# A fused attention, convolution and linear kernel: a new opening on TensorE, unit 1's edge additions moved to GpSimd, and a new order of calls for the first seven units

**Profile.** How to read it: one execution, slowest core, us unless ns; L and a number is a source line. 1 busy time by engine, 2 the same in 40 slices (tenths; PEclk the granted TensorE clock), 3 DMA queues, 4 the chain that set the end, 5 groups by cost and what they waited for, 6 DMA issues and landing times.

```text
span 431.2 us, 6643 instructions
## 1 busy us (share of the span) xinstructions
PE 411.4 (95%) x2149; PEld 347.8 (81%) x2149; DVE 357.6 (83%) x586; ACT 224.2 (52%) x471; POOL 352.3 (82%) x348
## 2 busy tenths in 40 slices
PE   5898699999999899999999999999999999999997
PEld 5797697787877787788888888888888888888886
DVE  2749988998989799899999889998989799993432
ACT  3436775617554734656556365647365465663700
POOL 6005879969998996999999989899989979999920
PEclk9579999999999999999999999999999999999999
DMA  8956959350486303494818191927165270816112
GB/s 282 418 209 234 363 175 413 132 168 8 151 318 200 124 5 123 135 394 132 327 30 294 31 354 38 309 114 240 80 225 196 61 263 19 304 29 245 51 50 99
DMA packets 22874, 79.13 MB, mean 184 GB/s; under 512 B 6056, under 2 KB 6696, under 8 KB 18856
## 3 DMA queue, kind: packets, MB, share of 16 engines
q1 hardware_dynamic: 22680, 78.32, 51.5%
q10 hardware_dynamic: 144, 0.13, 0.1%
HBM read 61.14 MB, written 17.30 MB: 182 GB/s over the span
## 4 chain that ended last, share of the span: by engine, by line
PE 57%; POOL 3%; DMA 1%; issue 0%; DVE 0%; POOLq 0%
PE p_f L1336 38%; PE p_conv L1330 14%; PE p_sm L1297 4%; DMA o_c<-o_dram 1%; POOL c_lo L513 1%; POOL xc L501 1%; PE p_sm L1312 1%; POOL xn L524 1%; POOL xc L506 0%; POOL xc L504 0%; PE p_conv L1336 0%; DMA o_dram<-o_sb 0%; DVE p_sm L967 0%; DVE xn L1014 0%; DVE rden L971 0%
## 5 line engine op out<-in xcount | busy, mean ns | idle before, releaser
L1336 PE MATMUL p_f<-w_ffn,u_hi 128*128 128x512 f32 (+1 forms) x512 | 194.4, 390 | 0.0
L1336 PE MATMUL p_f<-w_ffn,u_lo 128*128 128x512 f32 (+1 forms) x512 | 194.0, 389 | 0.0
L722 ACT ACTIVATE u_sb<-p_conv,u_bias,cols_sb 128x128 f32<-128x128 f32 x256 | 95.2, 460 | 41.0 <-PE p_conv L1330 40.8
L1336 PEld LDWEIGHTS p_f<-w_ffn,u_hi 128*128 128x128 f32 x512 | 96.2, 188 | 20.4
L1336 PEld LDWEIGHTS p_f<-w_ffn,u_lo 128*128 128x128 f32 x512 | 96.1, 188 | 20.3
L513 POOL TENSOR_TENSOR c_lo<-xc,c_hi 128x516 fp32r<-128x516 f32 (+1 forms) x66 | 82.6, 1261 | 5.3 <-issue 1.2
L712 ACT ACTIVATE c_hi<-xc 128x516 fp32r<-128x516 f32 (+1 forms) x68 | 41.4, 611 | 68.8 <-POOL xc L506 66.6
L524 POOL TENSOR_TENSOR xn<-xn,bias_n 128x1024 f32<-128x1024 f32 x32 | 76.4, 2404 | 0.1
L501 POOL TENSOR_TENSOR xc<-xc,o_c 128x384 f32<-128x384 f32 (+1 forms) x68 | 58.5, 861 | 19.8 <-DMA o_c<-o_dram 18.4
L1330 PE MATMUL p_conv<-c_hi,cw_hi 128*128 128x512 f32 (+1 forms) x136 | 54.3, 399 | 9.1 <-POOL c_lo L513 9.1
L531 POOL TENSOR_TENSOR xn<-xn,o_sb 128x1024 f32<-128x1024 f32 x32 | 60.9, 1926 | 0.1
(11 more groups left out here) (107 smaller groups left out, 491.1 us busy)
## 6 DMA issues: line engine op xcount, KB each, us to landing
xc<-xc_in_in SPq DMA_DIRECT2D x16, 1032.0 KB, 8.6
xn<-xn_in_in SPq DMA_DIRECT2D x16, 1024.0 KB, 7.0
out<-xn SPq DMA_DIRECT2D x31, 512.0 KB, 6.8
xt<-xt_in_in SPq DMA_DIRECT2D x15, 1024.0 KB, 8.3
o_c<-o_dram SPq DMA_DIRECT2D x15, 256.0 KB
xn<-wq_in SPq DMA_DIRECT2D x5, 512.0 KB, 10.2
xt<-wq_in SPq DMA_DIRECT2D x2, 512.0 KB, 5.0
xt<-xt_in_in SPq DMA_DIRECT2D x2, 512.0 KB, 7.9
```

Source lines behind the costliest of these rows:

```text
L722: ins = eng.activation(u_sb[:, g % 2, i * P:(i + 1) * P], p_conv[g % 2][:, i * P:(i + 1) * P], ACT.Identity, bias=u_bias[:, g, bat:bat + 1 ...
L1336: return mm(ffn_ps(k, part), u[:, (k // TU) % 2, r, t * P:(t + 1) * P], w_ffn[:, r, at:end], **flags)
```

**Starting point.**

| | us |
|---|---|
| median time of 3 runs (432.79 to 435.2) | 433.41 |
| the profiled execution's own time | 433.2 |
| its span | 431.2 |
| TensorE busy | 411.4 (95%) |
| VectorE busy | 357.6 (83%) |
| GpSimd busy | 352.3 (82%) |
| ScalarE busy | 224.2 (52%) |
| TensorE idle before convolutions, released by GpSimd's `c_low` | 9.1, in 11 waits |
| the last such wait ends, by the chain of waits | at 181.39 |

**Reference program.**

```python
agg_w = einsum('bk,koi->boi', att, weight)      # att: softmax of a 3-layer MLP of the condition
y = einsum('boi,bih->boh', agg_w, x) + agg_b    # per-batch mixing of 64 rows
q, k, v = y @ Wq, y @ Wk, y @ Wv                # one key and one value head
o = softmax(q k^T / sqrt(32)) v                 # per row: 32 x 32 scores, summed over heads
x = x + broadcast(o, 32)
c = conv1d(x, weight, groups=4, taps=9) + ctx + bias
x = x + c @ (scale * (unpack4(packed) - zero)).T + bias
```

**Patch.**

- TensorE: the early `keep_busy` calls (6, 2 and 2 dummy products, then 3) go; five stand right before the first `z_first`. The context product (`context`) moves from between `z_first(1)` and `z_first(2)` to before `turn_att`, into another PSUM bank. All mixing products now stand ahead of the `z_first` calls.
- VectorE: `logits` and `normal` stand ahead of the second piece of the weight sums; the two nibble operations move from before the first softmax into the first units; `add_edges` and its two `c_low` go.
- GpSimd: does all of unit 1's additions and low parts.
- All lists: a new order of calls for units 0 to 6, one unit more written out.

```diff
             eng.wait_ge(s_ones, 1)
-            keep_busy(6)
             mlp(0)
-            keep_busy(2)
             mlp(1)
-            keep_busy(2)
+            bias_rows()
             mlp(2)
-            bias_rows()
+            context()
             turn_att()
-            z_first(0)
-            keep_busy(3)
-            mixing_bias()
+            read_flag()
             mixing(0)
             mixing(1)
-            read_flag()
             mixing(2)
             mixing(3)
+            mixing_bias()
+            keep_busy(5)
+            z_first(0)
             z_first(1)
-            context()
             z_first(2)
...
             sum_heads(0)
-            sum_heads(1)
             logits()
             normal()
+            sum_heads(1)
+            mark_inexact()
             sum_heads(2)
-            mark_inexact()
...
             sum_heads(8)
-            low_nibbles()
             bias_of_qkv(0)
-            high_nibbles()
             softmax_top(0)
...
                 eng.tensor_tensor(x4[:, :, :, 0:3], x4[:, :, :, 0:3], o.unsqueeze(3).broadcast_to([P, n, DH, 3]), ALU.add).then_inc(s_add, 1)
-                if p == TU:
-                    return
                 eng.tensor_tensor(x4[0:64, :, :, 3], x4[0:64, :, :, 3], o[0:64], ALU.add).then_inc(s_add, 1)
...
-            add_edges()
             u_low(1, 0)
             sum_exp(2, 0)
-            turn_u(1, 1)
-            c_low(2, 0)
+            sum_exp(2, 1)
             turn_u(1, 2)
             u_low(1, 1)
-            c_low(2, 1)
...
             mix(0)
             project(1, 0)
             project(1, 1)
-            mix(1)
             project(2, 0)
             project(2, 1)
-            mix(2)
+            mix(1)
             project(3, 0)
             project(3, 1)
             project(4, 0)
             project(4, 1)
+            mix(2)
+            project(5, 0)
             conv(0, 0)
```

More of the change, by code:

```diff
@@ L376, in _ @@
             load_wq(8)
-            load_packed()
             load_x(1)
+            load_conv_weights()
             load_x(2)
             load_x(3)
-            load_conv_weights()
+            load_c(0)
             load_x(4)
-            load_c(0)
             save_o(0, 0)
+            load_packed()
             spread_first(0)
             load_x(5)
-            load_c(1)
             load_x(6)
             save_o(0, 1)
-            load_x(7)
+            load_n(0)
             spread_first(1)
             load_bias()
+            load_x(7)
+            load_c(1)
             save_o(1, 0)
@@ L404, in _ @@
             spread_o(2)
+            load_c(3)
+            load_x(9)
             store(0)
-            load_c(3)
+            load_x(10)
+            load_x(11)
             save_o(3, 0)
             save_o(3, 1)
+            store(2)
             spread_o(3)
-            store(2)
             store(1)
@@ L413, in _ @@
             load_n(3)
-            load_x(10)
-            store(3)
             save_o(4, 0)
             save_o(4, 1)
+            store(3)
             spread_o(4)
-            load_n(4)
-            load_c(5)
             store(4)
             store(5)
+            load_n(4)
             save_o(5, 0)
             save_o(5, 1)
+            load_c(5)
             spread_o(5)
+            load_c(6)
             load_n(5)
+            store(6)
             save_o(6, 0)
             save_o(6, 1)
-            store(6)
-            load_c(6)
             spread_o(6)
+            load_c(7)
             store(7)
-            load_c(7)
-            load_x(11)
             store(8)
             load_n(6)
-            for i in range(7, NU + 2):
+            save_o(7, 0)
+            save_o(7, 1)
+            store(9)
+            spread_o(7)
+            load_n(7)
+            store(10)
+            load_c(8)
+            load_x(12)
+            for i in range(8, NU + 2):
                 d = i - 2
@@ L557, in _ @@
             add_o(1, 1)
+            x_bias(0)
+            add_o(1, 2)
             c_low(1, 0)
+            add_o(1, 3)
             c_low(1, 1)
-            add_o(1, 2)
-            add_o(1, 3)
+            x_o(0)
             add_o(2, 0)
@@ L564, in _ @@
             add_o(2, 1)
+            c_low(1, 3)
+            c_low(2, 0)
+            c_low(2, 1)
+            x_bias(1)
             add_o(2, 2)
-            c_low(1, 3)
-            x_bias(0)
+            x_o(1)
             add_o(2, 3)
-            x_o(0)
             c_low(2, 2)
-            x_bias(1)
             c_low(2, 3)
             x_bias(2)
-            x_o(1)
             x_o(2)
-            x_bias(3)
-            x_o(3)
             add_o(3, 0)
             add_o(3, 1)
+            add_o(3, 2)
             c_low(3, 0)
-            add_o(3, 2)
+            add_o(3, 3)
             c_low(3, 1)
-            add_o(3, 3)
+            x_bias(3)
             c_low(3, 2)
+            x_o(3)
             c_low(3, 3)
@@ L616, in _ @@
             c_low(6, 0)
+            x_o(9)
             add_o(6, 2)
+            c_low(6, 1)
             add_o(6, 3)
-            c_low(6, 1)
             c_low(6, 2)
+            c_low(6, 3)
+            add_o(7, 0)
+            add_o(7, 1)
+            add_o(7, 2)
+            c_low(7, 0)
+            add_o(7, 3)
             x_bias(10)
-            c_low(6, 3)
+            c_low(7, 1)
+            x_o(10)
             x_bias(11)
-            x_o(10)
+            x_bias(12)
+            c_low(7, 2)
             x_o(11)
-            for p in range(7, NP):
+            c_low(7, 3)
+            x_o(12)
+            x_bias(13)
+            x_o(13)
+            for p in range(8, NP):
                 add_o(p, 0)
@@ L744, in _ @@
             copy_vk()
-            keep_mix_bias()
+            bias_of_u()
             mix_rows(0)
             mix_rows(1)
+            keep_bias()
+            keep_mix_bias()
             mix_rows(2)
@@ new lines, in _ @@
+            convert_weights(0, 1)
+            c_high(0, 1)
+            c_high(0, 2)
+            exp(1, 1)
+            u_copy(0, 0)
+            c_high(0, 3)
+            convert_weights(1, 0)
+            u_copy(0, 1)
+            z_copy(5)
+            c_high(1, 0)
+            u_copy(0, 2)
+            u_high(0, 0)
+            u_high(0, 1)
+            z_copy(6)
+            u_copy(0, 3)
+            c_high(1, 1)
+            u_high(0, 2)
+            u_high(0, 3)
+            convert_weights(1, 1)
@@ L791, in _ @@
+            u_copy(1, 0)
+            c_high(1, 2)
+            c_high(1, 3)
+            u_copy(1, 1)
+            exp(2, 0)
+            c_high(2, 0)
+            u_high(1, 0)
+            u_high(1, 1)
+            exp(2, 1)
+            c_high(2, 1)
+            u_copy(1, 2)
+            u_copy(1, 3)
+            u_high(1, 2)
+            u_high(1, 3)
+            u_copy(2, 0)
+            u_copy(2, 1)
             c_high(2, 2)
-            u_high(1, 2)
-            u_copy(1, 3)
-            u_copy(2, 0)
@@ L811, in _ @@
             c_high(3, 2)
             c_high(3, 3)
+            u_copy(3, 0)
+            z_copy(8)
             u_high(3, 0)
             u_copy(3, 1)
+            exp(4, 0)
             u_copy(3, 2)
             u_high(3, 1)
+            u_high(3, 2)
             u_copy(3, 3)
-            u_high(3, 2)
             u_high(3, 3)
-            exp(4, 0)
+            exp(4, 1)
             c_high(4, 0)
             c_high(4, 1)
-            exp(4, 1)
+            c_high(4, 2)
             u_copy(4, 0)
-            c_high(4, 2)
@@ L826, in _ @@
             c_high(4, 3)
+            u_high(4, 0)
+            z_copy(9)
+            exp(5, 0)
             u_copy(4, 1)
-            u_high(4, 0)
             u_copy(4, 2)
-            exp(5, 0)
+            u_copy(4, 3)
             u_high(4, 1)
@@ L833, in _ @@
             u_high(4, 2)
-            z_copy(9)
+            exp(5, 1)
             c_high(5, 1)
-            u_copy(4, 3)
-            exp(5, 1)
-            u_copy(5, 0)
             u_high(4, 3)
             c_high(5, 2)
+            c_high(5, 3)
+            u_copy(5, 0)
+            z_copy(10)
             u_copy(5, 1)
-            c_high(5, 3)
+            exp(6, 0)
             u_high(5, 0)
+            u_high(5, 1)
             u_copy(5, 2)
-            u_high(5, 1)
+            exp(6, 1)
             u_copy(5, 3)
             u_high(5, 2)
-            exp(6, 0)
             u_high(5, 3)
             c_high(6, 0)
-            exp(6, 1)
             c_high(6, 1)
+            u_copy(6, 0)
             c_high(6, 2)
-            u_copy(6, 0)
+            u_high(6, 0)
             c_high(6, 3)
-            z_copy(10)
             u_copy(6, 1)
-            u_high(6, 0)
             u_high(6, 1)
@@ L861, in _ @@
             u_copy(6, 3)
+            c_high(7, 0)
+            c_high(7, 1)
             u_high(6, 2)
+            exp(7, 0)
             u_high(6, 3)
-            exp(7, 0)
-            for p in range(7, NP):
+            exp(7, 1)
+            u_copy(7, 0)
+            u_high(7, 0)
+            u_copy(7, 1)
```

(264 more changed lines are left out.)

116 lines of the change are left out of this document (32 added, 84 removed).

**Predicted.** The prediction took TensorE to bound the kernel (busy 411.4 of 431.2 us). It summed 433.4 - 3.5 (opening) - 3 (waits for low parts) + 1 (new GpSimd waits) to about 428 us, range 422.5 to 433.5.

**After the run.** The edit saved 2.4% of the run time.

The changed kernel takes 423.2 us (median of 4 runs, 422.53 to 424.23) against 433.22 us: a ratio of 0.976, 95% interval 0.973 to 0.979, so 10.0 us less. Its profiled execution has a span of 421.4 us, against 431.2. The ratios in this document leave out slow runs, those more than 1.5% above the fastest of the same kernel.

What follows compares the result with a forecast made beforehand.

Steps and rivals of the forecast that it cites:

- TensorE bounds the kernel: Whole kernel: TensorE busy 411.4 of 431.2 us; a saving counts only if it shortens its work or waits before 181.39 us.
- The opening, 3.5 us: Before the first softmax, which starts the VectorE and GpSimd chain: it was to begin about 3.5 us earlier.
- the context product's gain: In the run of first-products: taking the context product (1.9 us) out gives up to 1.9 us, five dummies eating about half.
- Dense work brings the clock back some five steps earlier: In the run of first-products: dense TensorE work was to bring full clock some five steps earlier, saving 2.7 us.
- GpSimd's extra 6.7 us cost 1 us: Unit 1's additions and low parts: 6.7 us more GpSimd work, charged as 1 us of new waits.
- The new order removes about 3 us of the 9.1 us of waits: TensorE's waits for low parts, 9.1 us before: the new order of calls should remove about 3 us.

**Why the prediction was right, and where it was off.**

The direction and the range (422.5 to 433.5 us) held. The time forecast was 428 us, the measured one 423.2, so 4.8 us of the gain were not foreseen. The main cause of the 10 us is two gains of about the same size: a shorter opening (with the new opening alone 428.5 us; span 4.6 us shorter) and new lists of calls (the new order, with all of unit 1's additions on GpSimd) that take TensorE's waits for low parts away (with the new lists alone 428.9 us; span 4.4 us shorter). With both the span is 9.8 us shorter. The spans are of one trace of each kernel; in the times each half alone gained about 0.7%.

- *TensorE bounds the kernel, and only what it does or waits for early counts.* Right. The opening alone moved the first mixing (`mix(0)`) from 28.14 to 22.48 us and took 4.6 us off the span.
- *The opening, 3.5 us: 2.7 for the clock, and the context product's gain less what the dummies eat.* Too small: in the kernel after, the first mixing starts 5.3 us earlier. From the start of the second step of the first-products (`z_first`) to that of the last, 9.47 us became 4.75. Of these 4.7 us, 1.7 came from the context product, which went into time in which TensorE waits anyway, and 3.0 from the clock. That the five dummies eat about half of the context product's gain was right in size: with them the second step starts 0.9 us later than without (0.2 of this stand already ahead of the dummies). The forecast put at nothing that everything ahead of the run also comes earlier (the transposition of att at 9.0 us in place of 10.1, the second step without dummies 1.5 us earlier than before). So the start of the second step moved forward by 0.5 us, where the forecast had it moving back.
- *Dense work brings the clock back some five steps earlier.* The count held: before, steps started about 1.28 us apart up to the seventh, and after only the first two last as long. The reason given is shown only in part. With the mixing products and the context product moved out but no dummies, full clock came only in the sixth step. With the dummies but these products back inside the run, the clock rose, fell again, and five steps were at the low level; the kernel took 426.5 us. So here it took both, the dummies right ahead and an unbroken run behind them. That dense work by itself is the reason is not shown: before, TensorE was busy without a gap from 17.5 to 26.7 us, and the clock read 0.50 throughout. Putting back the early dummies (6, 2 and 2 around the three layers for att) changed nothing (423.8 us): they won a short spell of full clock that was lost again before the run. That the chip begins at the low level and work brings it up is what the Trainium skill says ("TensorE: Matmul & The Clock Gate", section "Part 1: The HAM clock gate"). The trace agrees: the products of the second layer take 0.69 us without early dummies and 0.53 behind them.
- *GpSimd's extra 6.7 us cost 1 us.* In the new order no such cost is to be seen, but the new order without the move was not run. In the old order the move alone made the kernel 1.7% slower (441.3 us against 433.1). At most about 5 of the 8.8 us in its trace come where the residual of the first output tile stands late in GpSimd's list: VectorE waited 6.42 us for it and TensorE 4.71 us for a low part, with low clock behind that. Another 3.3 us are a spell of low clock ahead of all moved calls. So the 1 us was too little for the old lists.
- *The new order removes about 3 us of the 9.1 us of waits.* This is the term that was mis-sized most: with the change 0.7 us are left, 8.4 less, and with the new lists alone 0.4 us. Low parts come earlier against TensorE's calls. In each trace GpSimd's waits for attention outputs go with it: 18.4 us before and 19.5 with the opening alone, 10.4 after and 10.0 with the lists alone. Which moved call did it was not isolated.
- *Not foreseen: new costs.* The third mixing waits 2.7 us for a ScalarE copy, which stands behind a softmax exponential for which ScalarE waited 6.1 us, and the low clock behind it costs about 3.3 us in two half projections and a convolution. Behind the first mixing the traces show 4.5 us less (403.1 to 398.5 us from it to the end). TensorE is idle 6.5 us less: 8.4 less in waits for low parts, 1.9 more in others (2.7 + 0.7 + 0.5 after, 1.6 + 0.4 before). It is busy 1.9 us more for the same 1,992 products (389.3 to 391.3 us). The low clock alone would make that 3.3; I can't assign the difference of 1.4 us to a row. These new costs, 1.9 and 3.3 us, nearly cancel the 5.4 us by which the term of the waits was too small. So that the time stayed within the range, 0.7 us above its lower bound, was in part luck.

**What to carry to other kernels.**

Before an expected bottleneck is bought off with dummy work, look for thin products inside the run that is to be fast, and move them into time in which the engine waits anyway: here that and the earlier start gave 4.2 us at the first mixing, and five dummies leading straight into the run 1.1 us more. When work moves to an engine that has room on average, look at what stands behind it in that engine's list: here one late residual blocked two other engines, and in the new order, where that residual stands ahead of the moved work, no such wait is left. Gains at the start and gains in later waits can add up. Here the waits were as long behind an earlier start (10.3 us against 9.1), so removing them was a second gain; a run of each half by itself shows it.

**What was unexpected of the hardware.**

- The granted clock in a trace's rows can be wrong until it first changes: the kernel after reads 1.00 from 13.5 to 16 us, where its dummies stand 0.25 us apart, as those right ahead of the run do in the trace with the early dummies put back, at a reading of 0.50. The Trainium skill warns that such clock records are not fully to be trusted ("TensorE: Matmul & The Clock Gate", section "Seeing it yourself"); the trace agrees.
- The low level can last while TensorE is busy without a gap: with the thin products inside the run it read 0.50 from 20 to 26 us at 3.00 busy us in each 3 us. In the kernel before it read 0.50 from 17.5 to 26.7 us in the same way.
- A wait that looks cheap can cost more than itself: in the kernel after, the low clock behind 2.69 us of waiting up to 41 us cost about 3.3 us more. The length of the wait does not tell it. Before, the products behind a wait of 2.43 us up to 48.94 us ran at full clock, and so did a projection behind a wait of 1.59 us (32 products in 3.74 us). In the kernel before with unit 1's additions moved to GpSimd and nothing else, the same projection behind the same 1.59 us took 6.60 us.
